# GNN, mixing and FFN block on one core: reordered opening, earlier attention-vector load, mixing banks freed in one pass

## What was changed

- Opening. The edges are converted to float by GpSimd instead of DVE, and GpSimd also computes `neg_mr`. `edgesT`, `biasT` and `bounds` are placed behind the first and second `ah` product; node tiles 3 and 4 are loaded behind the first weight piece, normalized and transposed between the `ah` products. The bias rows are issued behind the second piece, and the router weights have a semaphore of their own. The first weight pieces are split earlier, one at a time. The first chunk's one-hots are made behind the low part of `xnT` 4, and chunks start behind the fifth `ah` product instead of the fourth. The `ah` products use banks 0, 1, 4, 5 at first.
- Fillers. PE multiplies the identity by itself 11 times at the start, and 6, 2 and 8 times behind the first three `xnT`.
- `a_bc` of the third layer (its attention vectors) is loaded before the second half of the second layer's `h` steps are stored, instead of before the third layer's.
- Mixing. ACT frees the bank of q and of k after one pass that copies it; the squares are summed from the copy in SBUF. The factor of k's norm moves into `mix_c`. The row work behind part 2 is a function, `mixed_rows`, that for f = 3 runs at `agg` 2.
- Head 6's maxima (the seventh head) come behind `mix` (2, 2) instead of (2, 0). One set of softmax operations stands behind an ACT eviction instead of ahead of it.

```diff
-FIRST_CHUNK = 3
+WARM_AFTER = (6, 2, 8)
+WARM_AT = 2560
+FIRST_CHUNK = 4
...
     x_step("xnT", 0)
-    x_step("edgesT", width=1, where=[4, 5])
     x_step("xnT", 1)
     x_step("xnT", 2)
-    x_step("biasT", width=1, where=[4, 5])
...
-    between |= {(0, 0): lambda: (x_step("bounds", width=1, where=[4, 5]), x_step("xnT", 3)), (0, 1): lambda: x_step("xnT", 4)}
+    between |= {(0, 0): lambda: (x_step("biasT", width=1, where=[6, 7]), x_step("edgesT", width=1, where=[6, 7])),
+                (0, 1): lambda: (x_step("bounds", width=1, where=[6, 7]), x_step("xnT", 3, where=[2, 3])),
+                (0, 2): lambda: x_step("xnT", 4, where=[6, 7]), (0, 3): lambda: use_banks(0, 1, 2, 3, 6, 7)}
+    use_banks(0, 1, 4, 5)
...
+    if (name, *args) == ("ah", 0, 0):
+        return 1 - RING
     if kind == "H" and args[1] == 0:
-        return n0 - args[0]
+        return n0 - args[0] + (RAW + 1 - RING if args[0] == 1 else 0)
...
-             ("mzT", 0): (4, 5), ("mix", 2, 0): (6,), ("mix", 3, 0): (7,),
+             ("mzT", 0): (4, 5), ("mix", 2, 2): (6,), ("mix", 3, 0): (7,),
+MIXED_AT = {2: 3}
...
+            load_x(0, 1, 2)
             for n, (src, c) in enumerate(pieces):
+                if n == 1:
+                    load_x(3, 4)
...
-                if n == RAW - 1:
+                if n == 1:
...                                        (the bias rows)
+            pool.wait_ge(e_loaded, 64)
+            for w in range(2):
+                pool.tensor_copy(e_f[:, w, :], e_int[:, w, :]).then_inc(edges_f, 1)
...
             for layer in range(L):
-                if layer == 2:
-                    load_a(2)
                 for g in range(2):
+                    if (layer, g) == (1, 1):
+                        load_a(2)
...
+            def warm(n):
+                for _ in range(n):
+                    pe.matmul(ps[:, WARM_AT:WARM_AT + 128], ident[:, :], ident[:, :], start=True, stop=True)
+            pe.wait_ge(consts, 1)
+            warm(11)
...
                         v = halves(b)
-                        chain.link(act.activation(two(dst[:, :]), v, ACT.Identity, accum_out=mix_sum[:, 2 * part:2 * part + 1]))
-                        free(act.activation(v, v, ACT.Square, accum_out=mix_sum[:, 2 * part + 1:2 * part + 2]), job)
+                        free(act.activation(two(dst[:, :]), v, ACT.Identity, accum_out=mix_sum[:, 2 * part:2 * part + 1]), job)
+                        wait_freed(act, job)
+                        act.activation(junk_a[:, :], dst[:, :], ACT.Square, accum_out=mix_sum[:, 2 * part + 1:2 * part + 2]
+                                       ).then_inc(mix_summed, 1)
+                        if si == FIRST_MIX + 1:
+                            softmax_parts(SOFT[si])
...
                     lo_part(lo[:, :, c], hi[:, :, c], chunks_of(b), job)
+                    if name == "xnT" and t == NT - 1:
+                        dve.wait_ge(bounds_ready, 1)
+                        dve.wait_ge(iota_set, 1)
+                        make_chunk(0)
                 elif name == "ah":
+                    if (fo, half) == (0, 0):
+                        pump(2 - RING)
+                        x_tile(3)
...                                        (bias_col copied, e_ends reduced)
+                        pump(RAW - RING)
+                    elif (fo, half) == (1, 0):
+                        x_tile(4)
...
                     if part == 2:
-                        dve.wait_ge(mix_rr, f + 1)
+                        wait_freed(dve, ("mix", f, 1))
                         wait_filled(dve, job)
-                        free(dve.scalar_tensor_tensor(out=two(t_fm[:, :]), in0=two(k_fm[:, :]), scalar=mix_r[:, 1:2],
-                                                      in1=halves(b), op0=ALU.mult, op1=ALU.mult), job)
+                        free(dve.tensor_tensor(two(t_fm[:, :]), two(k_fm[:, :]), halves(b), ALU.mult), job)
...
+                        if f not in MIXED_AT.values():
+                            mixed_rows(f)
                 elif name == "agg":
+                    if args[0] in MIXED_AT:
+                        mixed_rows(MIXED_AT[args[0]])
```

More of the change, by code:

```diff
@@ L143, in plan, with use_banks @@
     between = {(half, fo): (lambda: some_count(1)) for half in range(2) for fo in range(KC) if half or fo >= FIRST_CHUNK}
-    between |= {(0, 0): lambda: (x_step("bounds", width=1, where=[4, 5]), x_step("xnT", 3)), (0, 1): lambda: x_step("xnT", 4)}
+    def use_banks(*which):
+        banks[:] = which
+    between |= {(0, 0): lambda: (x_step("biasT", width=1, where=[6, 7]), x_step("edgesT", width=1, where=[6, 7])),
+                (0, 1): lambda: (x_step("bounds", width=1, where=[6, 7]), x_step("xnT", 3, where=[2, 3])),
+                (0, 2): lambda: x_step("xnT", 4, where=[6, 7]), (0, 3): lambda: use_banks(0, 1, 2, 3, 6, 7)}
+    use_banks(0, 1, 4, 5)
     h_steps("ah", between)
@@ L376, in gnn_block @@
     ln_bias = small("ln_bias", [128, KC])
+    FCB = o[0]
     fcb_all = small("fcb_all", [128, 2 * QC * NE])
@@ L418, in gnn_block @@
     junk = take("junk", [125, 2, N], BF16)
+    junk_a = at("junk_a", [128, TP], BF16, FCB)
     o[0] = B
@@ L488, in gnn_block @@
         x_loaded = [sem(f"x_loaded{t}") for t in range(NT)]
-        e_loaded, c_loaded = sem("e_loaded"), sem("c_loaded")
+        e_loaded, c_loaded, r_loaded = sem("e_loaded"), sem("c_loaded"), sem("r_loaded")
         e_pad = sem("e_pad")
@@ L515, in gnn_block @@
         rden_ready, agg_freed = sem("rden_ready"), sem("agg_freed")
-        mix_rr, y_ready, y_stored = sem("mix_rr"), sem("y_ready"), sem("y_stored")
+        mix_summed, mix_rr, y_ready, y_stored = sem("mix_summed"), sem("mix_rr"), sem("y_ready"), sem("y_stored")
         y_loaded, xr_loaded, e_blk_set = sem("y_loaded"), sem("xr_loaded"), sem("e_blk_set")
@@ L622, in _, with load_x @@
         def _(sp):
-            for t in range(NT):
-                for p0, p1 in ((0, 112), (112, 125)):
-                    sp.dma_start(x_tm[p0:p1, t, :], a["x"][TT * t + p0:TT * t + p1, :]).then_inc(x_loaded[t], 16)
+            def load_x(*tiles):
+                for t in tiles:
+                    for p0, p1 in ((0, 112), (112, 125)):
+                        sp.dma_start(x_tm[p0:p1, t, :], a["x"][TT * t + p0:TT * t + p1, :]).then_inc(x_loaded[t], 16)
+            load_x(0, 1, 2)
             for n, (src, c) in enumerate(pieces):
+                if n == 1:
+                    load_x(3, 4)
                 if n >= RAW:
@@ L638, in _ @@
                         row += KC
-                    sp.dma_start(r_w[:, :, :], a["L0_ffn_r_w"].rearrange("(k p) n -> p k n", p=128)).then_inc(c_loaded, 16)
-                    sp.dma_start(r_b[:, :], a["L0_ffn_r_b"].rearrange("(a n) -> a n", a=1)).then_inc(c_loaded, 16)
+                if n == RAW - 1:
+                    sp.dma_start(r_w[:, :, :], a["L0_ffn_r_w"].rearrange("(k p) n -> p k n", p=128)).then_inc(r_loaded, 16)
+                    sp.dma_start(r_b[:, :], a["L0_ffn_r_b"].rearrange("(a n) -> a n", a=1)).then_inc(r_loaded, 16)
             wait_filled(sp, ("av", MH // 2 - 1))
@@ L692, in rstd_of @@
                 pool.tensor_tensor(rstd[0:TT, t:t + 1], var_eps[0:TT, t:t + 1], neg_half[0:TT, 0:1], ALU.pow).then_inc(rstd_ready, 1)
+                pool.wait_ge(rstd_ready, n + 1)
+                pool.tensor_scalar(neg_mr[0:TT, t:t + 1], mv[0:TT, t, 0:1], rstd[0:TT, t:t + 1], -1.0, ALU.mult, ALU.mult
+                                   ).then_inc(nmr_ready, 1)
             for t in (f0_hi, f0_lo, f1_hi, f1_lo):
@@ L697, in _ @@
             last.then_inc(pads, 1)
-            for t in range(NT):
+            for t in range(3):
                 rstd_of(t)
+            pool.wait_ge(e_loaded, 64)
+            for w in range(2):
+                pool.tensor_copy(e_f[:, w, :], e_int[:, w, :]).then_inc(edges_f, 1)
+            rstd_of(3)
+            rstd_of(4)
             chain.link(pool.memset(wide[:, :], 0.0))
@@ L748, in mix_factors @@
             def mix_factors(f):
-                wait_freed(pool, ("mix", f, 1))
+                pool.wait_ge(mix_summed, 2 * f + 2)
                 chain.link(pool.tensor_tensor(mix_r[:, :], mix_sum[:, 1:4:2], neg_half[:, 0:2], ALU.pow))
@@ L756, in mix_factors @@
                 chain.link(pool.tensor_tensor(mix_t[:, 5:6], mix_r[:, 0:1], mix_r[:, 1:2], ALU.mult))
+                chain.link(pool.tensor_tensor(mix_t[:, 5:6], mix_t[:, 5:6], mix_r[:, 1:2], ALU.mult))
                 pool.tensor_tensor(mix_c[:, :], mix_t[:, 4:5], mix_t[:, 5:6], ALU.mult).then_inc(mix_rr, 1)
@@ L1017, in _ @@
                 elif name == "biasT":
-                    pe.wait_ge(c_loaded, 16 * 12)
+                    pe.wait_ge(c_loaded, 16 * 10)
                     pe.transpose(ps[:, b:b + 60], bias_row[:, :], ident[0:60, 0:60]).then_inc(filled[b // 512], 1)
@@ L1067, in _ @@
                     chunk_transposes(b, x_tm[:, t, :]).then_inc(filled[b // 512], 1)
+                    if t < len(WARM_AFTER):
```

(51 more changed lines are left out.)

## The computation

```python
xn = layernorm(x)
x1 = relu(xn @ W_ah + b_ah)                       # "ah"
for W, a_s, a_d, b in three layers:
    h = (x1 @ W).reshape(N, 4, 192)               # "h"
    as_n, ad_n = (h * a_s).sum(-1), (h * a_d).sum(-1)
    e = leaky_relu(as_n[src] + ad_n[dst]); m = segment_max(e, dst)
    alpha = exp(e - m[dst]) / segment_sum(...)
    g = relu(segment_sum(alpha * h[src], dst) + b)     # "agg", "gT"
gnn = relu(concat(g) @ W_out + b_out)             # "wo"
q, k, v = split(xn @ w_qkv); q, k = q / norm(q), k / norm(k)     # norms over the nodes
d = 1 / (N + q * sum(k)); y = (v * k) * (q * k) * d    # "mix", elementwise per head channel
x = x + gnn + y @ w_proj + b_proj
x = x + ffn(layernorm(x))                         # attention, then a mixture of experts
```

## The kernel as it stood

| what | value |
|---|---|
| time, median of 3 runs | 1259.94 us (1259.5 to 1260.87) |
| profiled execution: time / span | 1262.26 us / 1260.4 us |
| mean granted clock of PE | 0.978 |
| PE busy | 1192.4 us (95%) |
| DVE busy | 752.1 us (60%) |
| ACT busy | 492.1 us (39%) |
| chain that ended last, by engine | PE 80%, DVE 10%, DMA 4%, ACT 2%, issue 2%, POOL 2% |

### Its profile

One profiled execution on the slowest core, in us unless ns is written; L12 is line 12 of the kernel. 1 busy time (PEld: TensorE's weight loads), 2 busy tenths in 40 slices (PEclk: granted clock), 3 DMA queues, 4 the chain that ended last, 5 costly groups with the idle time before them and its releaser, 6 DMA issues.

```text
span 1260.4 us, 20017 instructions
## 1 busy us (share of the span) xinstructions
PE 1192.4 (95%) x7793; PEld 1154.5 (92%) x7793; DVE 752.1 (60%) x1550; ACT 492.1 (39%) x761; POOL 154.6 (12%) x222
## 2 busy tenths in 40 slices
PE   5899989988999899999998979999999999999997
PEld 4788878988999899999998979999999999999996
DVE  6789875978577755467432468623662366236753
ACT  5222213257745656214113147512651265126510
POOL 2012222532221100103001110100000000000000
PEclk9899989998999899999999989999999999999998
DMA  6223344644533531822223433232222222222211
GB/s 181 74 77 110 91 95 119 178 148 115 143 76 94 134 88 45 246 67 76 87 64 125 136 98 104 65 86 77 76 75 75 78 76 71 77 80 76 63 38 61
DMA packets 142411, 121.06 MB, mean 96 GB/s; under 512 B 12208, under 2 KB 133172, under 8 KB 142322
## 3 DMA queue, kind: packets, MB, share of 16 engines
q1 hardware_dynamic: 125980, 79.60, 21.9%
q0 software_dynamic: 16016, 39.86, 11.8%
q10 hardware_dynamic: 326, 0.37, 0.1%
HBM read 106.74 MB, written 12.93 MB: 95 GB/s over the span
## 4 chain that ended last, share of the span: by engine, by line
PE 80%; DVE 10%; DMA 4%; ACT 2%; issue 2%; POOL 2%; DVEq 0%; SPq 0%; ACTq 0%; POOLq 0%
PE ps L903 51%; PE ps L914 18%; PE ps L998 7%; PE ps L1032 2%; DVE junk L1537 1%; DVE w_lo L1453 1%; DMA o_scr<-o_fm 1%; DVE prob L1518 1%; DVE oh_s L1581 1%; PE ps L926 1%; DMA a_bc<-in_L_gnn_a_dst_dram 1%; DMA as_row<-as_scr 1%; PE ps L1090 1%; DVE stats L1477 0%; DMA x_tm<-in_x_dram 0%
## 5 line engine op out<-in xcount | busy, mean ns | idle before, releaser
L903 PE MATMUL ps<-f_hi,w_hi 128*128 128x314 f32 x1008 | 248.7, 317 | 17.3 <-DVE w_lo L1845 5.7
L903 PE MATMUL ps<-f_lo,w_hi 128*128 128x314 f32 x1008 | 244.0, 312 | 0.0
L903 PE MATMUL ps<-f_hi,w_lo 128*128 128x314 f32 x1008 | 243.9, 312 | 0.0
L1453 DVE TENSOR_TENSOR w_lo<-w_raw,w_hi 128x768 fp32r<-128x768 f32 x185 | 177.9, 988 | 36.2 <-ACT w_hi L1215 35.8
L903 PEld LDWEIGHTS ps<-f_hi,w_hi 128*128 128x128 f32 x1008 | 176.6, 194 | 21.5 <-issue 9.1
L914 PE MATMUL ps<-w_hi,f_hi 128*125 128x384 f32 x540 | 186.8, 346 | 2.5 <-DVE f_lo L1561 1.1
L914 PE MATMUL ps<-w_lo,f_hi 128*125 128x384 f32 x540 | 183.0, 339 | 0.0
L914 PE MATMUL ps<-w_hi,f_lo 128*125 128x384 f32 x540 | 182.7, 338 | 0.0
L903 PEld LDWEIGHTS ps<-f_lo,w_hi 128*128 128x128 f32 x1008 | 176.5, 194 | 0.0
L903 PEld LDWEIGHTS ps<-f_hi,w_lo 128*128 128x128 f32 x1008 | 175.4, 193 | 0.0
L1406 ACT ACTIVATE w_hi<-w_raw 128x768 fp32r<-128x768 f32 x90 | 73.6, 840 | 167.9 <-PE ps L903 167.8
(11 more groups left out here) (252 smaller groups left out, 1506.4 us busy)
## 6 DMA issues: line engine op xcount, KB each, us to landing
w_raw<-in_L_ffn_proj_w_dram SPq DMA_DIRECT2D x48, 384.0 KB, 3.4
w_raw<-in_L_ffn_fc_w_dram SPq DMA_DIRECT2D x47, 384.0 KB, 3.7
w_raw<-in_L_ffn_W_w_dram SPq DMA_DIRECT2D x24, 384.0 KB, 3.7
rows<-mz_scr POOLq DMA_DIRECT2D x24, 312.5 KB, 5.6
w_raw<-in_L_gnn_W_dram SPq DMA_DIRECT2D x18, 384.0 KB, 3.5
w_raw<-in_L_mix_w_qkv_dram SPq DMA_DIRECT2D x18, 384.0 KB, 6.4
w_raw<-in_L_gnn_W_out_dram SPq DMA_DIRECT2D x18, 384.0 KB, 4.3
h_scr<-h_st POOLq DMA_DIRECT2D x30, 188.5 KB, 5.2
```

Source lines behind the costliest of these rows:

```text
L903: ins = pe.matmul(ps[:, b + o:b + o + HT], w, x[:, k, c0:c0 + HT], start=(k == 0 and i == 0), stop=(k == nk - 1 and i == 2))
L1453: return dve.tensor_tensor(w_lo[:, n_slot, :], w_raw[:, n_raw, :], w_hi[:, n_slot, :].bitcast(F32), ALU.subtract)
```

## Expected

PE was taken as the engine that ends last where the change acts. Opening 8.5, attention vectors 6 and mixing 5 sum to 19.5 us off 1259.9, so 1240.5 us, range 1233 to 1249.

## On the chip

The kernel now needs 0.82% less time.

The changed kernel took 1250.04 us (median of 4 runs, 1249.22 to 1251.34) beside 1260.4 us for the kernel before in the same comparison: a ratio of 0.9918, 95% interval 0.9906 to 0.993, or 8.8 to 11.9 us less. The forecast was 19.5 us less, 1240.5 us, with a range that ended at 1249. The direction held and the size was about half.

The account below looks back on a forecast made before the run.

Parts of the forecast that it names:

- The opening: Start of the kernel, up to the fourth `ah` product: less idle PE and slow clock, 10 us by its parts, taken as 8.5.
- the fourth product no longer waits for the one-hots: Opening, fourth `ah` product: PE's idle time of 4.9 us and 2.3 us of slow product behind it are saved.
- The first product: Opening, first `ah` product: starts a little over 1 us before 18.20, since fewer splits precede it; counted as 1 us.
- DVE's denser queue: Opening: DVE does the same work between products that follow each other faster, so 10 us is taken as 8.5.
- The fillers: Opening, first `ah` product: filler products on PE save about 2 us of slow clock.
- The attention vectors: Third layer: loading half a layer earlier removes DVE's 4.6 us wait and the slow `h` product (4.96 us, not 3.35): 6 us.
- The mixing: Mixing: 4.8 us of PE waiting and perhaps 1 of clock saved, less about 1 that DVE gives back: 5 us.
- The 4.8 us wait: Mixing: PE waits for a bank that ACT's square pass frees, ACT being behind a softmax; 4.8 us to be saved.
- the place of the seventh head's maxima: Mixing: softmax's DVE half waited for the seventh head's row; moving the maxima, with one-pass freeing, gives 4.8 us.
- the two passes over the bank: Mixing: freeing the bank after one pass, together with moving the maxima, gives 4.8 us.

## Review

### Why the prediction was wrong: the opening's stall moved instead of going

The changed kernel is 10.3 us faster (1250.04 against 1260.4), where 19.5 were forecast. The early load of the attention vectors gave about 4.9 of it, the mixing's edits about 4 and the opening about 1.3, where it was to give 8.5. The main cause of the shortfall is that PE's stall in the opening, 4.85 us before, did not go: one of 4.58 us stood a step earlier.

- **The opening, forecast 8.5 us, is where the forecast failed.** With the opening changed, and the early load and the mixing's reordering put back (the one-pass bank release stayed in), the kernel took 1259.37 us against 1260.8, 0.1 to 2.5 us less; its trace is 2.5 us ahead at the last transposed sum of the graph part. The step that failed is "the fourth product no longer waits for the one-hots", counted as 4.9 us of idle time and 2.3 of slow clock recovered. It is true that it no longer waits for them. But PE idles 4.58 us just ahead, before the transposes of the fifth node tile, and the granted clock is 0.67 in the 5.2 us behind, against 0.53 in the 5.7 us behind the old stall. The new order put that tile's statistics (DVE) and normalization (ACT) in program order ahead of the second `ah` product's eviction; its low part stands ahead of the bounds on DVE; and the bounds hold the banks which the transposes want. The tile itself is normalized only 2 us into the stall.
- That the tile's place in the order is the cause was shown by moving it: with its statistics taken earlier on DVE, and its normalization behind the second product's eviction on ACT instead of ahead of it, PE did not stall, the clock stayed at 1.00, the last `ah` product was evicted 4.49 us earlier, and the kernel took 1247.12 us, 2.8 us less than the changed one by the ratios (0.2 to 5.3) and 4.5 by the trace at the end of the `h` products. So the moved stall accounts for 2.8 to 4.5 of the 7.2 us that the opening fell short. Even without it the time is near the upper end of the forecast's range, 1249, and not at its middle, 1240.5.
- **The rest of the opening's lead was partly a loan.** The first product started 2.2 us earlier, where the forecast counted 1. The opening alone is 6.06 us ahead at the last `ah` product. One interleaved piece of the counts fewer stands before it, and is paid back as 0.55 us behind the first `h` and 2.04 at the last count (interval of 5.20 us instead of 3.16). Where chunks, weight splits and dot products meet on DVE, between the seventh and ninth `h`, 1.43 us more are lost, and 0.84 at the twelfth; 1.66 come back later. 6.06 - 0.20 - 0.55 - 1.43 - 0.84 + 1.66 - 2.04 is 2.66, what is left at the last `h`. The forecast named DVE's denser queue and allowed 1.5 us for it. This is read from the traces; no run takes these losses away one by one.
- **The fillers**, forecast 2 us, gave 0.9 by the trace at the end of the `ah` products and 2.5 by the times (0.4 to 4.6) when they alone were left out. Kernels with the same opening differ by 0.7 us at that place, so the trace alone does not settle it. PE does run the first product at full clock with them (0.38 us where it was 0.60), but what follows hangs on ACT and DVE: without fillers the stall is 3.73 us instead of 4.58. This term is open within that range.
- **The attention vectors**, forecast 6 us, were right within the error: the early load alone, in the old kernel, gave 4.9 us (3.5 to 6.3), 1255.1 against 1260.8 us. Reading a wait of DVE together with the slow product behind it sized this well.
- **The mixing**, forecast 5 us, has about 4 left by difference of the times (10.3 less 4.9 and 1.3, with more than 2 us of uncertainty) and 2.7 by difference of the traces (10.23 at the last `gT`, 2.50 of it by the opening, 5.03 by the load at the last `h`). So the sum was not far off, but its reasons were. The 4.8 us wait came from ACT idling 11.26 us for the DMA of the softmax rows ahead of an eviction; neither the place of the seventh head's maxima nor the two passes over the bank made it, since with both of them changed and only the order of softmax and eviction as before it was there at 4.52 us. DVE did wait for the seventh head's row in the kernel before, but only for 0.63 us (ahead of 262.55). Nor was it worth its length. With those softmax operations put back ahead of the eviction alone, the wait came back and the kernel took 1251.74 us, 1.8 us more by the middles, a difference that is not clear of noise; by the traces the stretch from the landed rows to the first head's sums grew by 1.66 us (22.87 and 21.21). The rest of the wait lay beside the flight of the rows, which the first head's softmax waits for in any case. An edit that the forecast gave no price did at least as much: the deferred row work of the fourth mixing step. With it undone alone the kernel took 1253.32 us, 3.0 us more (0.6 to 5.4).
- The Trainium skill's page "Perfetto Trace Analysis", section "Optimization Strategy", says to take the gaps on the engine that is to be sped up and ask which semaphore ends each. The trace agrees as far as finding them goes: both the gap of 4.85 us and that of 4.58 were found so. The case adds that the answer must be asked again of the new order.
- The Trainium skill's page "TensorE: Matmul & The Clock Gate", section "What's actually happening", has 1.2 GHz as the level of an idle TensorE. The trace agrees: the clock was 1.00 up to each of the two stalls, and 0.53 and 0.67 on average in the stretch behind, with products at 1.2 GHz in all or part of it.

In short: of the 9 us that were missing, about 7 lie in the opening, where one stall of 4.6 us with its slow clock stood in place of the old one (2.8 to 4.5 us), and the lead that was left was in part work put off and in part lost again where DVE is dense.

### What to carry to other kernels

When a step that holds up the main engine is moved behind it, walk through the new program order of every engine and ask what each bank release now stands behind: here a node tile's layer norm came to stand ahead of it on two engines. Compare leads only at events with the same work behind them. Before a wait of the main engine is priced at its length, find out what else runs beside it up to the next point where all meet: here a DMA was in flight that the next stage waited for in any case, and the 4.5 us wait was worth 1.7 us there. A wait on one engine that the trace puts down to another's eviction should be followed one step further, to what that engine was idle for.

### What the hardware showed unasked

A stall of nearly the same length cost more or less clock. In the 5.7 us behind 4.85 us of idle time the granted clock was 0.53; behind 4.58 us it was 0.70, with products back at 0.31 us each from 3.6 us on, where they had taken 0.47; and behind 4.42 us, in the kernel with the opening alone, it was 0.57. The last two kernels have the same opening, so the difference is not one of the order of work. And kernels with the same schedule up to a point differed by 0.7 us there: the run with only the softmax order put back was 0.70 us later at the last `ah` product, though its opening is the changed kernel's, so leads under a microsecond in single traces say little.
